# Graph 0 written out of the loop, with a new order of loads and of weight work ahead of it

### Which function is being tuned?

```python
h = maximum(layernorm(x), 0)
query, keyt, value = h @ Wq.T + bq, h @ Wk.T + bk, h @ Wv.T + bv
weight = adj * exp(query @ keyt.T)
x = x + (weight / sum(weight, keys)) @ value
```

### What does the change do?

Loads: the first half of graph 0's x goes first on both queues, then the weights of pieces 0 and 1, Wv as two loads of 512 KB, the second half of x, and pieces 2 and 3; Wk goes by SyncE and Wq by ScalarE. TensorE transposes Wv before most of M's products. The products for a and bq.bk leave the prologue: they run inside graph 0's V stage, behind its fourth tile, into `o_ps[0]`, after ScalarE has taken M's part out of it. bq.bk is first a VectorE product by column. ScalarE instead of VectorE spreads bq over rows. Half of M's high parts are taken inside graph 0's V stage. For that, TensorE and ScalarE have graph 0 written out; their loops run over graphs 1 to 14. VectorE, GpSimd and SyncE keep their loops. VectorE's order is new, and it normalises 9 and 8 blocks of the halves instead of 10 and 6.

```diff
-    FIRST_BY_VECTOR = (10, 6)
+    FIRST_BY_VECTOR = (9, 8)
...
-        mT_full = (e_sb[:, 0], e_sb[:, 1], prob_sum[:, :], spare[:, :])
-        ones = c_block
+        mT_full = (prob[:, 2], prob[:, 3], prob_sum[:, :], spare[:, :])
...
+        def load_wk(queue, c):
+            queue.dma_start(wk_in[:, c], wk[c * P:(c + 1) * P, :]).then_inc(wqk_loaded[c], 16)
+
+        def load_wq(queue, c):
+            queue.dma_start(wq_in[:, c], wq[c * P:(c + 1) * P, :]).then_inc(wqk_loaded[c], 16)
+
+        def load_wv(queue, c):
+            queue.dma_start(wv_in[:, c:c + 2, :], wv[c * P:(c + 2) * P, :].rearrange("(c p) d -> p c d", p=P)
+                            ).then_inc(wv_loaded, 16)
 
 
         @block.sync
...
-            load_wqk(sp, 0)
-            for g in range(2, QUADS):
+            for g in range(2):
                 load_first_x(sp, 0, g)
-            for g in range(QUADS):
+            load_wk(sp, 0)
+            load_wk(sp, 1)
+            load_wv(sp, 0)
+            for g in range(2):
                 load_first_x(sp, 1, g)
-            sp.dma_start(wv_in[:, :, :], wv.rearrange("(c p) d -> p c d", p=P)).then_inc(wv_loaded, 16)
-            load_wqk(sp, 3)
+            load_wk(sp, 2)
+            load_wk(sp, 3)
             sp.dma_start(bv_rep[:, :], bv.rearrange("(a d) -> a d", a=1).partition_broadcast(P)
                           ).then_inc(bv_loaded, 16)
 
-            sp.wait_ge(wb_done, 1)
+            sp.wait_ge(c_done, 1)
             sp.wait_ge(mT_done, 1)
+            sp.wait_ge(bk_rows_ready, CH)
             load_adj(0, 0)
             load_adj(0, 1)
 
...
-            for half in range(HALVES):
+            def first_normalisation(half):
                 reciprocal_std(0, half)
                 pool.wait_ge(rstd_ready, half + 1)
                 shifts(norm_blocks(half))
 
+            first_normalisation(0)
             for c in range(1, CH):
                 pool.wait_ge(bk_rows_ready, c + 1)
                 if c > 1:
@@ -387,6 +400,7 @@
                     pool.wait_ge(wq_bk_ready, c - 1)
                 pool.tensor_tensor(wq_bk, bk_rows[0] if c == 1 else wq_bk, bk_rows[c], ALU.add
                                    ).then_inc(wq_bk_ready, 1)
+            first_normalisation(1)
             for e in range(CH):
                 pool.wait_ge(mT_hi_ready, e + 1)
                 pool.tensor_tensor(mT_lo[:, e], mT_full[e], mT_hi[:, e].bitcast(F32), ALU.subtract
...
+            def weights_hi(e):
+
+                features = o_ps[:, e].rearrange("q (p e) -> q e p", e=CH)
+                act.activation(mT_full[e].rearrange("q (e p) -> q e p", e=CH), features, ACT.Copy)
+                act.activation(mT_hi[:, e].rearrange("q (e p) -> q e p", e=CH), features, ACT.Copy
+                               ).then_inc(mT_hi_ready, 1)
+
+            def query_terms():
+
+                act.wait_ge(a_done, 1)
+                act.activation(a_col[:, :], o_ps[:, 0, 0:CH], ACT.Copy).then_inc(a_ready, 1)
+                act.activation(bqk[:, :], o_ps[:, 0, CH:CH + 1], ACT.Copy).then_inc(a_ready, 1)
+                act.wait_ge(a_ready, 2)
+
...
+            def graph(b, following, first=False):
                 for i in range(TILES):
                     act.wait_ge(v_done, TILES * b + i + 1)
                     act.activation(v_hi[:, i], work[:, V_BANK[i]], ACT.Copy).then_inc(v_hi_ready, 1)
+                    if first and i in (1, 2):
+                        weights_hi(i + 1)
+                    if first and i == 3:
+                        query_terms()
...
-            for g in range(2):
+            for g in range(2, QUADS):
                 load_first_x(act, 0, g)
-            load_wqk(act, 1)
+            load_wq(act, 0)
             act.dma_start(bq_col[:, :], bq.rearrange("(c p) -> p c", p=P), allow_slow_non_contiguous=True
                           ).then_inc(biases_loaded, 16)
             act.dma_start(bk_col[:, :], bk.rearrange("(c p) -> p c", p=P), allow_slow_non_contiguous=True
                           ).then_inc(biases_loaded, 16)
-            load_wqk(act, 2)
+            load_wq(act, 1)
+            load_wv(act, 2)
+            for g in range(2, QUADS):
+                load_first_x(act, 1, g)
+            load_wq(act, 2)
+            load_wq(act, 3)
+
             act.wait_ge(biases_loaded, 32)
-            for c in range(2):
-                key_bias_rows(c)
+            act.wait_ge(consts_ready, 1)
+            for c in range(CH):
+                act.activation(bq_rep[:, c], ones[:, :], ACT.Copy, scale=bq_col[:, c:c + 1]
+                               ).then_inc(bq_rep_ready, 1)
+            key_bias_rows(0)
+            key_bias_rows(1)
+            for e in range(CH - 1):
+                weight_hi(e)
             first_normalised(0)
-            weight_hi(0)
-            weight_hi(1)
-            hidden_hi(0, 0)
+            weight_hi(CH - 1)
             key_bias_rows(2)
-            hidden_hi(0, 1)
-            hidden_hi(0, 2)
             key_bias_rows(3)
-            hidden_hi(0, 3)
-            weight_hi(2)
-            weight_hi(3)
+            for g in range(CH):
+                hidden_hi(0, g)
             first_normalised(1)
-            act.wait_ge(wb_done, 1)
+            act.wait_ge(c_done, 1)
             for g in range(QUADS):
                 rows = slice(g * SQ, (g + 1) * SQ)
-                act.activation(c_block[rows, :], work[rows, C_BANK, g * P:(g + 1) * P], ACT.Copy)
-            act.activation(a_col[:, :], work[:, A_BANK, 0:CH], ACT.Copy)
-            act.activation(bqk[:, :], work[:, A_BANK, CH:CH + 1], ACT.Copy).then_inc(wb_ready, 1)
-            for g in range(CH, GROUPS):
-                hidden_hi(0, g)
+                act.activation(c_block[rows, :], work[rows, C_BANK, g * P:(g + 1) * P], ACT.Copy
+                               ).then_inc(c_ready, 1)
             act.wait_ge(mT_done, 1)
-            for e in range(CH):
-
-                features = o_ps[:, e].rearrange("q (p e) -> q e p", e=CH)
-                act.activation(mT_full[e].rearrange("q (e p) -> q e p", e=CH), features, ACT.Copy)
-                act.activation(mT_hi[:, e].rearrange("q (e p) -> q e p", e=CH), features, ACT.Copy
-                               ).then_inc(mT_hi_ready, 1)
-            act.wait_ge(wb_ready, 1)
-            with act.Fori(0, B - 1) as b:
+            act.wait_ge(wq_bk_ready, CH - 1)
+            hidden_hi(0, CH)
+            weights_hi(0)
+            hidden_hi(0, CH + 1)
+            weights_hi(1)
+            hidden_hi(0, CH + 2)
+            hidden_hi(0, CH + 3)
+
+            graph(0, True, first=True)
+            with act.Fori(1, B - 1) as b:
                 graph(b, True)
             graph(B - 1, False)
 
...
+                dve.wait_ge(a_ready, 2)
...
-            dve.wait_ge(consts_ready, 1)
             dve.wait_ge(biases_loaded, 32)
-            for c in range(CH):
-                last = dve.tensor_scalar(bq_rep[:, c], ones[:, :], bq_col[:, c:c + 1], None, ALU.mult)
-            last.then_inc(bq_rep_ready, 1)
+            dve.scalar_tensor_tensor(out=unused[:, 0:CH], in0=bq_col[:, :], scalar=1.0, in1=bk_col[:, :],
+                                     op0=ALU.mult, op1=ALU.mult, accum_out=bq_bk[:, 0:1]).then_inc(bq_bk_ready, 1)
             deviations(0, sum_bank, 0)
             variance(0, sum_bank, 0)
+            for e in range(CH - 1):
+                wvT_low(e)
+            dve.wait_ge(rstd_ready, 1)
+            normalise(first_blocks_by(FIRST_BY_VECTOR, 0, 0))
+            wvT_low(CH - 1)
             dve.wait_ge(x_loaded[1], 16 * QUADS)
             row_stats(range(BPH, BLOCKS))
             mean_sums(0, 1)
-            dve.wait_ge(rstd_ready, 1)
-            mine = first_blocks_by(FIRST_BY_VECTOR, 0, 0)
-            normalise(mine[:5])
+            transpose_xn(0, 0)
+            transpose_xn(0, 1)
             deviations(0, sum_bank, 1)
-            normalise(mine[5:])
+            hidden_lo(0, 0)
+            transpose_xn(0, 2)
             variance(0, sum_bank, 1)
-            wvT_low(0)
-            wvT_low(1)
-            hidden_half(0, 0)
-            wvT_low(2)
-            wvT_low(3)
+            hidden_lo(0, 1)
+            transpose_xn(0, 3)
+            hidden_lo(0, 2)
+            hidden_lo(0, 3)
             dve.wait_ge(rstd_ready, 2)
             normalise(first_blocks_by(FIRST_BY_VECTOR, 1, 0))
             hidden_half(0, 1)
 
-            dve.wait_ge(wb_ready, 1)
+            dve.wait_ge(c_ready, QUADS)
+            dve.wait_ge(bq_bk_ready, 1)
...
+                    if first and V_BANK[i] == C_BANK and i < TPH:
+                        pe.wait_ge(c_ready, QUADS)
...
                     last.then_inc(v_done, 1)
+                    if first and i == 3:
+                        query_terms()
...
+            def query_terms():
+
+                pe.wait_ge(mT_hi_ready, 1)
+                pe.wait_ge(wq_bk_ready, CH - 1)
+                for e in range(CH):
```

(84 more changed lines are left out.)

### What does the profiler show before the change?

One profiled execution on the slowest core, in us unless ns is written; L12 is line 12 of the kernel. 1 busy time (PEld: TensorE's weight loads), 2 busy tenths in 40 slices (PEclk: granted clock), 3 DMA queues, 4 the chain that ended last, 5 costly groups with the idle time before them and its releaser, 6 DMA issues.

```text
span 2137.5 us, 29401 instructions
## 1 busy us (share of the span) xinstructions
PE 2121.4 (99%) x9296; PEld 1749.3 (82%) x9296; DVE 1645.4 (77%) x3793; ACT 781.3 (37%) x1415; POOL 628.0 (29%) x406
## 2 busy tenths in 40 slices
PE   7999999999999999999999999999999999999999
PEld 5888888888888888888888888888888888888887
DVE  5877887777887778787687887778777787777855
ACT  4243342423425233252433424334242342523421
POOL 3141422404224042430424314042240423404222
PEclk8999999999999999999999999999999999999999
DMA  6333233332232332323332333323333223233211
GB/s 138 84 88 90 44 110 63 98 79 59 99 79 79 79 81 82 73 79 93 84 89 49 96 81 90 87 46 111 59 98 79 59 99 79 79 79 82 76 40 59
DMA packets 215369, 172.02 MB, mean 80 GB/s; under 512 B 8432, under 2 KB 205040, under 8 KB 207216
## 3 DMA queue, kind: packets, MB, share of 16 engines
q1 hardware_dynamic: 212592, 169.64, 31.7%
q10 hardware_dynamic: 2688, 1.58, 0.3%
HBM read 137.63 MB, written 33.55 MB: 80 GB/s over the span
## 4 chain that ended last, share of the span: by engine, by line
PE 98%; DVE 1%; DMA 1%; SPq 0%; ACT 0%; issue 0%; POOL 0%; DVEq 0%
PE work L806 22%; PE work L808 22%; PE work L807 22%; PE o_ps L808 11%; PE o_ps L806 11%; PE o_ps L807 11%; DMA xn<-in_x_dram 1%; SPq L234 0%; PE o_ps L899 0%; DVE stats L512 0%; DVE prob L639 0%; DVE res L699 0%; DVE xn L592 0%; PE work L949 0%; PE work L952 0%
## 5 line engine op out<-in xcount | busy, mean ns | idle before, releaser
L727 DVE TENSOR_TENSOR prob<-e_sb,prob 128x512 f32<-128x512 f32 x256 | 223.0, 871 | 266.3 <-ACT e_sb L447 264.9
L806 PE MATMUL work<-hT_hi,uT_hi 128*128 128x512 f32 x1024 | 398.3, 389 | 0.0
L807 PE MATMUL work<-hT_lo,uT_hi 128*128 128x512 f32 x1024 | 398.3, 389 | 0.0
L808 PE MATMUL work<-hT_hi,uT_lo 128*128 128x512 f32 x1024 | 398.3, 389 | 0.0
L806 PE MATMUL o_ps<-v_hi,pT_hi 128*128 128x512 f32 x1024 | 398.3, 389 | 0.0
L807 PE MATMUL o_ps<-v_lo,pT_hi 128*128 128x512 f32 x1024 | 398.3, 389 | 0.0
L808 PE MATMUL o_ps<-v_hi,pT_lo 128*128 128x512 f32 x1024 | 398.3, 389 | 0.0
L351 POOL TENSOR_TENSOR prob_sum<-prob 128x512 f32<-128x512 f32 x32 | 41.5, 1298 | 1039.4 <-DVE prob L727 1039.4
L351 POOL TENSOR_TENSOR prob_sum<-prob_sum,prob 128x512 f32<-128x512 f32 x192 | 264.1, 1376 | 225.5 <-DVE prob L727 225.5
L447 ACT ACTIVATE e_sb<-work,s_col 128x512 f32<-128x512 f32 x256 | 175.7, 686 | 391.7 <-PE work L808 391.2
L670 DVE STREAM_TRANSPOSE prob<-adj_in 128x512 f32<-128x512 f32 x256 | 280.6, 1096 | 0.0
(11 more groups left out here) (87 smaller groups left out, 3043.3 us busy)
## 6 DMA issues: line engine op xcount, KB each, us to landing
adj_in<-in_adj_dram SPq DMA_DIRECT2D x256, 256.0 KB, 4.5
res<-in_x_dram SPq DMA_DIRECT2D x32, 1024.0 KB, 4.8
xn<-in_x_dram SPq DMA_DIRECT2D x126, 256.0 KB, 5.5
out_dram<-res SPq DMA_DIRECT2D x31, 1024.0 KB, 4.0
res<-in_L_gnn_Wv_w_dram SPq DMA_DIRECT2D x1, 1024.0 KB, 11.8
out_dram<-res SPq DMA_DIRECT2D x4, 256.0 KB, 2.7
adj_in<-in_L_gnn_Wk_w_dram SPq DMA_DIRECT2D x2, 256.0 KB, 6.9
xn<-in_x_dram ACTq DMA_DIRECT2D x2, 256.0 KB, 5.8
```

Source lines behind the costliest of these rows:

```text
L727: dve.tensor_tensor(prob[:, u % RING], e_sb[:, u % 2], prob[:, u % RING], ALU.mult).then_inc(prob_ready, 1)
L806: pe.matmul(out_ps, lhs_hi, rhs_hi, start=first, stop=False)
L807: pe.matmul(out_ps, lhs_hi, rhs_lo, start=False, stop=False)
L808: return pe.matmul(out_ps, lhs_lo, rhs_hi, start=False, stop=last)
```

### How fast was the old version?

| | us |
|---|---|
| time before, median of 3 | 2139.25 (2136.87 to 2142.26) |
| the profiled execution: its time / its span | 2139.31 / 2137.5 |
| busy in the span: TensorE (PE) | 2121.4 (99%) |
| VectorE (DVE) | 1645.4 (77%) |
| ScalarE (ACT) | 781.3 (37%) |
| GpSimd (POOL) | 628.0 (29%) |

### What was predicted before the run?

TensorE, never idle from graph 0's V stage on, was taken as the bound, so only that stage's start counts. 10.3 - 1 - 2.5 - 1 = 5.8 us gained gives 2133.5 us, between 2129.0 and 2138.5.

### What happened to the run time?

The kernel needs nearly the same time, 0.22% less.

The changed kernel takes 2135.2 us (median, 2134.27 to 2136.64) against 2139.98 us for the kernel before, timed on the same chip: ratio 0.9978, 95% interval 0.9970 to 0.9986, 4.8 us. It is faster, by less than 0.3%. The profiled spans are 2133.3 and 2137.5 us, 4.2 us apart.

What follows compares the result with a forecast made beforehand.

Steps and rivals of the forecast that it cites:

- Only an earlier V stage moves the end: TensorE, graph 0: no idle time from the V stage on, so only its start, 42.65 us before, or a new wait counts.
- 4.56 us of waiting: TensorE ahead of the query bias products, before the V stage: this idle time goes, a gain of 4.56 us.
- 3.84 us of bias products: TensorE ahead of the V stage: the query bias products, 2.00 + 1.84 us, leave that place.
- 1.88 us of half clock: Four last weight-product passes ahead of the V stage: 3.76 us at granted clock 0.51, estimated 1.9 us at full clock.
- The second half's statistics queue behind nine normalisations: VectorE: x's second half still lands near 19.80 us, so its 3.19 us of statistics wait behind nine normalisations.
- TensorE waits 2.5 us for Wv and the second variance fold: TensorE ahead of the V stage: new waits for Wv and later that fold, about 2.5 us together, taken off the gain.
- 1 us for the bias products inside the V stage: Graph 0's V stage on TensorE: five small products come back there, estimated at 1 us at full clock.
- 1 us of waiting at the fifth V tile: Graph 0's V stage: ScalarE reaches the V evictions late, behind c_block, two weight splits and four hidden groups; 1 us allowed.
- The strongest way to be slower, to 2148 us: Late ScalarE evictions hold the V stage: TensorE idles 5 us, then half clock for some 10 us; slower had chance 0.05.
- the prediction's own pair (3.76 and 1.9 us): Four last weight-product passes ahead of the V stage: 3.76 us at half clock, estimated 1.9 us at full clock.
- The V stage starts near 36 us: TensorE, graph 0: forecast start of the V stage, 42.65 us before, going with a total of 2133.5 us.

### Why was the prediction right in time and side, and wrong in the sum?

**The main cause.** Before, graph 0's V stage could start only when three chains had come in: Wv's low parts from VectorE (38.5 us), the bias terms from ScalarE (42.06 us, behind ten normalisations) and M on TensorE (V at 42.65 us). The change brings the first and the third forward and moves the second out of the way. Wv is transposed earlier, by the loads in the order of that work, and its last low part is ready at 25.26 us; TensorE is done with M as the V stage starts; and the bias terms no longer stand ahead of the stage. They are hardly earlier themselves, the bias block at 41.36 instead of 41.81 us, but the V stage waits for it only at its third tile. With that wait still ahead of the first tile the stage could not have begun before 41.36 us in this trace; no run put it back alone. The V stage starts at 37.63 us. That is 5.0 us; the bias products take back 1.9 us inside the V stage, and the rest of that stage is 1.1 us shorter (23.45 us before, 24.20 - 1.89 after), since its first tiles no longer run at half clock (1.2 of 2.4 GHz). That makes 4.27 us at the start of the U stage (66.10 and 61.83 us). The spans differ by 4.2 us.

**That no single wait is the cause, the runs show.** With only the bias products moved into the V stage the kernel before took 2136.73 us (0.9994, interval across 1), 1.4 us less by the medians: TensorE waited 5.03 us for Wv's low part instead of 4.56 us for the products' operand. With the products cut to five in place it took 2136.72 us (0.9993, across 1), and with the wait filled by other matmuls as well 2138.74 us (1.0001): TensorE then waited for ScalarE's bias terms. With the products put back ahead of the V stage of the changed kernel it still took 2134.99 us (0.9984), as their operand is ready at 27.9 us in the changed kernel. With the first weight pieces loaded ahead of x again the changed kernel took 2135.88 us (0.9988), and with all loads of before under the new order of work 2136.79 us (0.9992). Nor is it that x arrives earlier by itself: the first statistics start 3.8 us earlier, but TensorE's first fold of them only at 15.29 instead of 15.84 us, as it stands behind three products. So by these runs and their traces the new order of work needs the new loads, and the two carry most of the gain. The new loads under the old order of work were not tried, nor how the order's part divides between VectorE and ScalarE, and the intervals of neighbouring runs overlap: how much each part gives stays open.

Point by point, each step of the prediction in short and then what was measured:

- Only an earlier V stage moves the end. Right: the U stage starts 4.27 us earlier, the span is 4.2 us shorter, and TensorE stays 100% busy behind it.
- Ahead of the V stage 4.56 us of waiting, 3.84 us of bias products and 1.88 us of half clock go, 10.3 us together. This is the step that failed. The prediction took TensorE's own wait and the slow work behind it as the loss. They covered other chains: with the wait filled, five products instead of eight and the last passes for M in 2.91 instead of 3.76 us, the V stage of the kernel before still began at 42.37 us. The prediction also left out that TensorE starts 4.6 us later with x loaded first, at 10.04 instead of 5.45 us, so its idle time ahead of the V stage is the same 12 us (12.12 and 12.50 us). The 3.84 us did go, but the 1.88 us did not: the passes for M took 20.43 us instead of 20.11.
- The second half's statistics queue behind nine normalisations, and TensorE waits 2.5 us for Wv and the second variance fold. The queue is there (25.17 instead of 19.80 us) and the waits for the second half's two folds, of the means and of the variances, cost 1.03 + 1.43 = 2.46 us. There was no wait for Wv, so the size came out partly by luck. Behind those waits the clock fell from 32 to 36 us, which had no price in the sum. With the two waits filled by other matmuls the six passes there took 2.94 instead of 4.64 us; VectorE's low part of h then set the start, and it leaves 1.0 us to gain in the changed kernel (ready at 36.64 us). The ratio of 0.9980 is too coarse to show that.
- 1 us for the bias products inside the V stage. 1.89 us: the term was about half of what they took.
- 1 us of waiting at the fifth V tile, because ScalarE comes late. None: behind the products the tile starts at once, and no wait inside the V stage is in the trace. The strongest way to be slower, to 2148 us, rested on this wait. Its sum was also too high: it counted some 10 us at half clock as 10 us lost, where the prediction's own pair (3.76 and 1.9 us) makes that 5, and still subtracted the gain that it called eaten.
- The V stage starts near 36 us, and the time is 2133.5 us. 37.63 us and 2135.2 us. The prediction's own terms would have put the V stage at 42.65 - 10.3 + 2.5 = 34.9 us. That the range held is in good part luck: the start came 2.8 us less early than the terms say (5.0 instead of 7.8 us) and the products cost 0.9 us more, while the wait that never came (1.0 us) and the V stage's first tiles at full clock (1.1 us, not in the sum) made up for 2.1 of these 3.7 us.

TensorE's first passes in the changed kernel took twice as long as later ones, and the granted clock does not show it: six passes took 5.41 us from 10.04 us on, 0.90 us each, where eight passes took 3.60 us at 24.11 us, 0.45 us each, and the windows from 10 to 15 and from 20 to 25 us both show a granted clock of 1.00. The Trainium skill ("TensorE: Matmul & The Clock Gate", Part 1: The HAM clock gate) says that the throttled state is the default and that activity releases it; by that, the durations here agree and the record does not. The same page warns in that part against fully trusting the trace's single clock events; if the first passes ran at half clock, this pair of rows is a case of it, but no run here rules out another cause of their length.

### What carries over to other kernels?

Before a wait is counted as a gain, list every input of the work behind it with the time at which each is ready: here a wait of 4.56 us stood in front of two other inputs that came at 38.5 and 42.06 us, little ahead of the V stage at 42.65 us. Taking it away alone, by moving the products behind it or by filling it, gave 1.4 and 0.6 us by the medians, with intervals across 1. An input that cannot come earlier can sometimes be waited for later: the bias block did so at the third tile. Filling an engine's wait to hold its clock helps only as far as that engine's work is what the next stage waits for; here the next input left 1.0 us. An engine that starts later and then runs through can beat one that starts early and stops: in these traces three products begun at 4.58 us, followed by a wait of 4.93 us and half clock, were worth 1.35 us less at the U stage than the same products begun at 10.04 us.

### What did the runs show of the hardware?

TensorE's clock also fell without a long wait in front. With 4.46 us of extra matmuls in the wait of the kernel before, the engine had no wait over 0.4 us from 20.5 us on up to the products; the granted clock was 1.00 from 34 to 35 us, 0.84 from 35 to 36 us and 0.50 from 36 to 37 us, so it fell while TensorE worked on the eight one-column bias products, from 33.45 us to the next pass at 36.74 us.

Loads land at different times from one execution to the next: in five kernels with the load order of before, VectorE's first statistics began at 10.41, 11.09, 12.19, 12.28 and 12.79 us. That is half of the effect under study, and it shifts the U stage: counted from the start of the second statistics, that start is 46.3 us in the kernel before, 46.2 with the wait filled and 46.4 with five products and the wait filled, but 45.6 with five products alone and 44.5 with the products moved into the V stage. For differences this small, medians or such distances are needed, not the absolute times of one trace.
